# Layer-1 coefficients in one transfer a block, x stationary in the mixing, layer-2 input by selection tables

## The chip, the cores and the metric

One Trainium2 chip, all 8 cores, one image of the batch on each core, with no exchange between them. The metric is device time in microseconds of the slowest core; the kernel before takes 333.79 us (median of 3 runs, 333.6 to 335.77).

## The reference, cut to what matters

```python
def _L0_conv_ref(x, coeff_real, coeff_imag, proj):       # R, modes 32 x 32, Cin; proj 32 x 32
    Wc = jnp.einsum('or,rijc->oijc', proj, coeff_real) + 1j * jnp.einsum('or,rijc->oijc', proj, coeff_imag)
    x_ft = jnp.fft.rfftn(x, axes=(-2, -1))
    out_modes = jnp.einsum('bcij,oijc->boij', x_ft[:, :, :m1, :m2], Wc[:, :m1, :m2, :])
...
    x = x + _L0_conv_ref(_gn(x), L0_conv_coeff_real, L0_conv_coeff_imag, L0_conv_proj)
    x = x + _L1_conv_ref(_gn(x), L1_conv_w1_real, L1_conv_w1_imag, L1_conv_w2_real, L1_conv_w2_imag)
```

x is 8 x 32 x 512 x 512 in float32 (32 MB a core). Each layer normalizes groups of two channels, takes a few low modes of the 2-D Fourier transform, mixes the 32 channels mode by mode with complex coefficients, transforms back and adds the result to x. Layer 1 has 32 x 32 modes (8 MB of coefficients, the same for all cores); layer 2 has 12 x 12 modes at either end of one axis (2.25 MB).

## The kernel before, in words

Every core works in five stages, each engine with an instruction list written out by hand, joined by semaphores.

First pass. SP loads 32 channels of 1 MB each (`load_x`, L357) into 21 slots of `xres`; a slot is used again when its channel has been read. TensorE makes the row transform of two channels at a time (`row_transform`, L404), turns the result (L418) and makes the column transform (L428); ScalarE copies between the steps and squares the even channels, VectorE squares the odd ones (L792). `take` (L446) sorts the modes into `spec`, for eight pairs of channels at a time.

Layer-1 mixing. The modes are worked through in eight blocks `b` of four rows of frequencies. `load_w0` (L340) brings a block's real and imaginary coefficients in eight transfers of 32 partitions x 4 KB, two quarters of the partitions from SP's queue and two from ScalarE's, into a ring of three slots of `xres` (11 to 13). SP's first three blocks stand in its queue right behind x and two arrays of layer-2 weights (L383); ScalarE issues its halves at the end of the first pass (L747 to L754). From the fourth block on, each load waits for the mixing of the block whose slot it takes. VectorE transposes each half of a block in 32 x 32 pieces (`turn_w0`, L832), GpSimd scales x into block-diagonal columns `xbd` (`scale_x`, L896; two buffers), and `mix` (L494) does 64 matmuls with the coefficients stationary and 8 columns of `xbd` moving. ScalarE moves the products out of PSUM (`products`, L708) to `ym`, for four, two and two blocks at a time. `added_spectra` (L506) adds the projected products to the own spectra in `sx`, from which the energies of the second normalization are summed (`energy`, L716; `totals`, L565).

Layer 2. Its input is the own spectra picked by 48 matmuls with the tables `arr` (`own_input1`, L479) plus the projected products (`added_input1`, L526, 21 calls), in `lin`; scaled into `prod` it meets the weights `w1` in 144 matmuls (`layer1`, L573). `inverse_input0` (L558) and `inverse_input1` (L586) put both layers' modes in `csb`.

Output. For each channel in `ORDER` TensorE makes rows (L593) and columns (L606), VectorE adds to x (L874), ScalarE splits off upper bits (L722) and issues the store (L728). 18 channels are still in `xres`; 14 are loaded once more by SP (`load_again`, L365): three into the ring's slots as the last mixes free them, two into `w1` behind layer 2, the rest as stores free their slots.

## Time and profile before

| | us |
|---|---|
| median of 3 runs | 333.79 |
| time of the profiled execution | 334.48 |
| span of its slowest core (core 2) | 332.7 |
| spans of the 8 cores | 324.4 to 332.7 |

A profile shows one execution on one core, from its first to its last instruction. Every engine works through its own list; "idle before" is put down to what released the engine at last, and the chain of waits follows the end of the program back through these releases. "issue" in it is time in which the engine waited for nothing that the profile shows. "PE" is TensorE's matmuls, "PEld" its weight loads, "DVE" VectorE, "ACT" ScalarE, "POOL" GpSimd, "SPq" and "ACTq" the engines as issuers of transfers. A float32 matmul shows as two entries, each with a weight load. The DMA share is the mean busy share of the core's 16 DMA engines.

### The profile page before, as it was taken

What the parts mean: (1) busy time and instruction counts of PE and PEld (TensorE: products, weight loads), DVE (VectorE), ACT (ScalarE), POOL (GpSimd) and SP (SyncE); (2) the same over time, 40 slices, a digit from 0 to 9 for tenths busy, and PEclk for the clock granted to TensorE, in tenths of its full rate; (3) what the DMA queues carried; (4) which work ended last, traced back from release to release, by engine and by line L of the source; (5) the groups of instructions that cost most, each with busy time, mean ns of one, the idle gap of its engine ahead of it and who ended that gap; (6) DMA issues with size and microseconds to landing.
All of it is one profiled execution on the core that took longest, in us unless ns stands there. A gap on an engine that the chain in (4) does not pass through costs nothing.

```text
span 332.7 us, 6109 instructions; the slowest of 8 cores (324.4 to 332.7 us)
## 1 busy us (share of the span) xinstructions
PE 238.9 (72%) x2554; PEld 134.7 (40%) x2554; DVE 166.9 (50%) x256; ACT 86.3 (26%) x172; POOL 23.4 (7%) x44
## 2 busy tenths in 40 slices
PE   0769997989988772643745899999999779994000
PEld 0224443436434262643644735555554445552000
DVE  0223523523532204835410149999999679997000
ACT  2246855545755321000000111121212021210000
POOL 2000000000000005344510000000000000000000
PEclk9979999999999787555555569999999979998555
DMA  7999999999999999548956079999999999999995
GB/s 216 320 343 336 346 342 336 353 338 347 339 324 289 197 212 192 149 110 214 255 170 217 4 252 226 286 293 348 328 331 334 330 392 345 346 352 350 349 357 217
DMA packets 15435, 94.65 MB, mean 284 GB/s; under 512 B 2480, under 2 KB 2608, under 8 KB 5552
## 3 DMA queue, kind: packets, MB, share of 16 engines
q1 hardware_dynamic: 8880, 55.33, 54.2%
q10 hardware_dynamic: 6528, 38.93, 35.7%
q8 instruction: 20, 0.33, 0.4%
q14 instruction: 7, 0.06, 0.1%
HBM read 60.70 MB, written 33.55 MB: 283 GB/s over the span
## 4 chain that ended last, share of the span: by engine, by line
DMA 25%; PE 22%; issue 19%; DVE 14%; SPq 10%; ACTq 1%; ACT 1%; DVEq 0%
DMA xres<-in_x_dram 21%; DVE xres L879 12%; SPq L363 10%; DMA xres<-n_L_conv_coeff_real_dram 4%; PE pa L500 4%; PE pb L602 3%; PE pa L413 3%; DVE gs L871 2%; PE m L580 1%; PE m L500 1%; PE t L616 1%; PE pb L560 1%; PE t L617 1%; PE pa L616 1%; PE m L616 1%
## 5 line engine op out<-in xcount | busy, mean ns | idle before, releaser
L413 PE MATMUL pa<-xres,const 128*64 128x512 f32 x256 | 66.7, 645 | 25.1 <-DMA xres<-in_x_dram 25.1
L800 DVE SCALAR_TENSOR_TENSOR junk_d<-xres 128x1024 bf16<-128x1024 f32 x32 | 39.2, 1225 | 73.5 <-DMA xres<-in_x_dram 72.9
L668 ACT ACTIVATE gs<-pb 128x512 fp32r<-128x512 f32 x32 | 19.4, 605 | 96.4 <-PE pa L617 27.1
L413 PEld LDWEIGHTS pa<-xres,const 128*64 128x64 f32 x256 | 17.8, 145 | 50.7 <-issue 50.5
L602 PE MATMUL pb<-spec,zall 112*32 112x512 f32 x256 | 37.4, 660 | 0.7 <-issue 0.7
L677 ACT ACTIVATE junk_a<-xres 128x1024 bf16<-128x1024 f32 x32 | 33.7, 1055 | 6.3 <-DMA xres<-in_x_dram 5.8
L836 DVE STREAM_TRANSPOSE xres<-xres 128x1024 f32<-128x1024 f32 x16 | 19.3, 1233 | 18.9 <-DMA xres<-n_L_conv_coeff_real_dram 14.8
L500 PE MATMUL pa<-xbd,xres 128*32 128x8 f32 x768 | 12.2, 202 | 21.2 <-issue 14.8
L879 DVE TENSOR_TENSOR xres<-t,xres 128x512 f32<-128x512 f32 x40 | 25.7, 684 | 1.5 <-PE t L617 1.3
L871 DVE TENSOR_TENSOR gs<-pb,gs 64x512 fp32r<-64x512 f32 x32 | 22.2, 694 | 7.8 <-ACT gs L668 6.9
L879 DVE TENSOR_TENSOR xres<-pa,xres 128x512 f32<-128x512 f32 x40 | 25.7, 684 | 0.3
L879 DVE TENSOR_TENSOR xres<-m,xres 128x512 f32<-128x512 f32 x40 | 25.7, 684 | 0.3
L433 PEld LDWEIGHTS pb<-const,turn 128*128 128x128 f32 x128 | 15.5, 191 | 14.0 <-issue 11.4
L901 POOL TENSOR_SCALAR xbd<-turn,sv 32x96 f32<-32x96 f32 x32 | 19.8, 619 | 19.1 <-PE pa L500 12.2
L616 PE MATMUL t<-ci_hi,gs 128*128 128x512 f32 x44 | 19.1, 433 | 2.5 <-DVE gs L871 2.0
L500 PEld LDWEIGHTS pa<-xbd,xres 128*32 128x32 f32 x768 | 11.4, 156 | 22.1 <-issue 15.5
L616 PE MATMUL pa<-ci_hi,gs 128*128 128x512 f32 x42 | 18.0, 429 | 2.7 <-DVE gs L871 2.2
L616 PE MATMUL m<-ci_hi,gs 128*128 128x512 f32 x42 | 17.7, 421 | 1.7 <-DVE gs L871 1.1
L433 PE MATMUL pb<-const,turn 128*128 128x64 f32 x128 | 17.7, 281 | 1.6 <-ACT turn L668 1.6
L617 PE MATMUL t<-ci_lo,gs 128*128 128x512 f32 x44 | 17.7, 403 | 0.0
L617 PE MATMUL pa<-ci_lo,gs 128*128 128x512 f32 x42 | 16.9, 403 | 0.0
L617 PE MATMUL m<-ci_lo,gs 128*128 128x512 f32 x42 | 16.5, 393 | 0.0
(106 smaller groups left out, 199.3 us busy)
## 6 DMA issues: line engine op xcount, KB each, us to landing
xres<-in_x_dram SPq DMA_DIRECT2D x44, 1024.0 KB, 31.4
out_dram<-xres ACTq DMA_DIRECT2D x28, 1024.0 KB, 28.8
xres<-n_L_conv_coeff_real_dram SPq DMA_DIRECT2D x16, 128.0 KB, 4.0
xres<-n_L_conv_coeff_imag_dram SPq DMA_DIRECT2D x16, 128.0 KB, 5.5
xres<-n_L_conv_coeff_real_dram ACTq DMA_DIRECT2D x16, 128.0 KB, 5.5
xres<-n_L_conv_coeff_imag_dram ACTq DMA_DIRECT2D x16, 128.0 KB, 5.8
w<-in_x_dram SPq DMA_DIRECT2D x2, 1024.0 KB, 8.7
out_dram<-xres ACTq DMA_DIRECT2D x4, 512.0 KB, 4.3
```

The source lines that it names most:

```text
L363: sp.dma_start(xbuf(c % NS), xv[c]).then_inc(s_x[c % NS], 16)
L413: last = nc.tensor.matmul(fa[s % 2][64 * i:64 * i + 64, :], con("row_dft", 64 * j, 64), xres[:, at:at + W], start=(j == 0), stop=(j == NJ ...
L433: last = nc.tensor.matmul(zb[:, 0:2 * K0], cols[:, P * w:P * w + P], con("col_dft", 64 * w, 64), start=(w == 0), stop=(w == NW - 1))
L500: last = nc.tensor.matmul(ymix[b][32 * j:32 * j + 32, at:at + 8], xres[:, w0_at(b, f) + C * kx:w0_at(b, f) + C * kx + C], view(xbd, 512 * ...
L602: last = nc.tensor.matmul(g_rows[q % 2][32 * t:32 * t + 32, :], lhs, row_inv[0:INV_K, H * (t % 2):H * (t % 2) + H], start=True, stop=True)
L616: nc.tensor.matmul(yb[u % NY], lhs, ci_hi[:, :], start=True, stop=False)
L617: nc.tensor.matmul(yb[u % NY], lhs, ci_lo[:, :], start=False, stop=True).then_inc(s_y, 1)
L677: nc.scalar.activation(junk_a[:, :].bitcast(BF16), xres[:, at:at + 1024], ACT.Square, accum_out=sq[:, NP * n + s:NP * n + s + 1]).then_inc ...
L800: nc.vector.scalar_tensor_tensor(junk_d[:, :].bitcast(BF16), xs, 1.0, xs, ALU.mult, ALU.mult, accum_out=sq[:, NP * (2 + n) + s:NP * (2 + n ...
L871: nc.vector.tensor_tensor(low, g_rows[q % 2][64:128, :], low.bitcast(FP32), ALU.subtract)\
L879: nc.vector.tensor_tensor(xs, yb[u % NY], xs, ALU.add).then_inc(s_add, 1)
L901: nc.gpsimd.tensor_scalar(view(xbd, 512 * (b % 2) + 4 * q, [[16, K0], [1, 3]], 32, 32 * q), view(xt, b, [[32, K0], [8, 3]], 32, 32 * q), s ...
```

## The change

The coefficients of a block come in two transfers, real and imaginary, each over all 128 partitions, all from SP's queue; frequency `8q + b` instead of `4b + q` belongs to quarter q of block b. The ring has five slots, two of them in the tile `w1`, so five blocks are asked for ahead and the weights of layer 2 are loaded behind the fifth mix. In `mix` x is now the stationary operand (32 columns of `xbd`) and 128 columns of coefficients move; a block takes 16 matmuls, whose result has the products of four frequencies beside each other, one quarter of them wanted. VectorE turns each block's result (`turn_products`), ScalarE picks the wanted pieces into `ym` (`products`), and ScalarE and GpSimd share the scaling of x. The own spectra are sorted with 9 matmuls instead of 32. The layer-2 input is made with tables: one matmul picks from the own spectra (`own1`), three from layer 1's modes in `csb` (`add1`, `add1_first`, `add1_swap`); VectorE turns the sum into `lin_t` and halves its first 32 columns. The last channel comes in two halves, VectorE squares both channels of the last pair, and the last pair's modes are taken by themselves. The second part of the constants has 1769 columns instead of 1548.

The diff, cut to its core:

```diff
 def freq(q, b):
-    return 4 * b + q
+    return 8 * q + b
...
 RING0, NR = 11, 3
...
+RING = [RING0, RING0 + 1, RING0 + 2, NS, NS + 1]
+HEAD = 5
...
 def ring(b):
-    return RING0 + b % NR
+    return RING[b % len(RING)]
...
-        ymix = [pa[:, 0:512]] * 4 + [m1[:, :]] * 2 + [pa[:, 512:1024]] * 2
+        ymix = [pb[:, 0:512], pb[:, 512:1024], m1[:, :], pa[:, 512:1024]]
+        inv0 = [pa[:, 0:512], pb[:, 0:512]]
...
-        def load_w0(eng, b, quads):
-
+        def load_w0(eng, b):
             for f, src in enumerate((coeff_re, coeff_im)):
-                for q in quads:
-                    eng.dma_start(view(xres, w0_at(b, f), [[1, K0 * C]], 32, 32 * q),
-                                  src[:, freq(q, b)].rearrange("r x c -> r (x c)")).then_inc(s_w0[b][f], 16)
-
-        W0_DMAS = 4 * 16
+                tile, at = w0_part(b, f)
+                part = bass.AP(tensor=src.tensor, offset=src.offset + b * K0 * C,
+                               ap=[[8 * K0 * C, 4], [K0 * K0 * C, 32], [1, K0 * C]])
+                eng.dma_start(tile[:, at:at + K0 * C], part).then_inc(s_w0[b][f], 16)
...
+                if c < C - 1:
+                    sp.dma_start(xbuf(c % NS), xv[c]).then_inc(s_x[c % NS], 16)
+                else:
+                    for n in range(2):
+                        part = slice(1024 * n, 1024 * n + 1024)
+                        sp.dma_start(xbuf(c % NS)[:, part], xv[c][:, part]).then_inc(s_last[n], 16)
...
-            load_w1(sp, (0, 1))
-            for b in range(NB):
-                if b < NR:
-                    used = (ring(b)) // 2 + 1
-                    sp.wait_ge(s_fa, used)
-                    sp.wait_ge(s_sqa, 2 * used)
-                    sp.wait_ge(s_sqd, 2 * used)
-                else:
-                    sp.wait_ge(s_mix, b - NR + 1)
-                load_w0(sp, b, (0, 1))
-                if b == NR - 1:
-                    sp.wait_ge(s_sqd, C)
-                    sp.dma_start(junk_d[:, :], col_inv).then_inc(s_ci, 16)
+            used = (RING0 + NR - 1) // 2 + 1
+            sp.wait_ge(s_fa, used)
+            sp.wait_ge(s_sqa, 2 * used)
+            sp.wait_ge(s_sqd, 2 * used)
+            for b in range(HEAD):
+                load_w0(sp, b)
+            sp.wait_ge(s_sqd, NSQ_D)
+            sp.dma_start(junk_d[:, :], col_inv).then_inc(s_ci, 16)
+            for b in range(HEAD, NB):
+                sp.wait_ge(s_mix, b - len(RING) + 1)
+                load_w0(sp, b)
+            sp.wait_ge(s_mix, len(RING))
+            load_w1(sp, range(4))
...
             def own_input1():
-                for kx in range(K1):
-                    for arr in range(4):
-                        last = nc.tensor.matmul(lin[32 * arr:32 * arr + 32, 24 * kx:24 * kx + 24],
-                                                view(spec, kx, [[K0, C]]),
-                                                con("arr" if kx else "arr0", 24 * arr, 24),
-                                                start=(kx == 0), stop=False, skip_group_check=True)
-                last.then_inc(s_lx, 1)
+                nc.tensor.matmul(lin[:, 0:K1 * C], con("own1"), spec[:, 0:K1 * C], start=True, stop=False,
+                                 skip_group_check=True).then_inc(s_lx, 1)
...
-            def mix(b):
-                pe.wait_ge(s_xbd, 4 * (b + 1))
-                for f in range(2):
-                    pe.wait_ge(s_tr, 2 * b + f + 1)
-                    for kx in range(K0):
-                        j, at = kx % 4, 64 * (kx // 4) + 8 * b
-                        last = nc.tensor.matmul(ymix[b][32 * j:32 * j + 32, at:at + 8],
-                                                xres[:, w0_at(b, f) + C * kx:w0_at(b, f) + C * kx + C],
-                                                view(xbd, 512 * (b % 2) + 16 * kx + 1 - f, [[4, 4], [1, 2]]),
-                                                start=(b in (0, 4, 6) and f == 0 and kx < 4), stop=(f == 1), skip_group_check=True)
-                last.then_inc(s_mix, 1)
+            def mix(b, f):
+                if f == 0:
+                    pe.wait_ge(s_xbd, 4 * (b + 1))
+                    pe.wait_ge(s_xbdp, 4 * (b + 1))
+                    if b >= 4:
+                        pe.wait_ge(s_turned, b - 3)
+                pe.wait_ge(s_tr, 2 * b + f + 1)
+                tile, at = w0_part(b, f)
+                for s in range(2):
+                    for g in range(4):
+                        xs = 512 * (b % 2) + 256 * f + 64 * g + 32 * s
+                        last = nc.tensor.matmul(ymix[b % 4][32 * g:32 * g + 32, P * s:P * s + P], xbd[:, xs:xs + 32],
+                                                view(tile, at + C * (16 * s + g), [[4 * C, 4], [1, C]]),
+                                                start=(f == 0 and s == 0), stop=(f == 1), skip_group_check=True)
+                if f:
+                    last.then_inc(s_mix, 1)
...
             def added_input1():
-                pe.wait_ge(s_ymq, 1)
...
-                for j in range(4):
-                    k0 = 1 if j == 0 else 0
-                    n, col, at = 3 - k0, 2 * K1 * (4 * k0 + j), 64 * k0
-                    add(rows_of(0, col, [[96, n], [1, 24]]), lhs(proj_bd, j),
-                        view(ym, at, [[64, n], [1, 24]]))
-                    add(rows_of(1, col, [[96, n], [2, K1]]), lhs(proj_neg, j),
-                        view(ym, at + 1, [[64, n], [2, K1]]))
-                    add(rows_of(1, col + 1, [[96, n], [2, K1]]), lhs(proj_bd, j),
-                        view(ym, at, [[64, n], [2, K1]]))
...
-                add(rows_of(1, 1, [[1, 1]]), cen, ym[0:32, 0:1]).then_inc(s_yl, 1)
+                pe.wait_ge(s_low1, 1)
+                nc.tensor.matmul(lin[:, 0:K1 * C], con("add1", 0, P, 64), csb[0:64, 0:K1 * C], start=False, stop=False,
+                                 skip_group_check=True)
+                nc.tensor.matmul(lin[:, 0:C], con("add1_first", 0, P, 64), csb[0:64, 0:C], start=False, stop=False,
+                                 skip_group_check=True)
+                nc.tensor.matmul(lin[:, 0:C], con("add1_swap", 0, P, 64), view(csb, 1, [[2, NP], [-1, 2]], 64),
+                                 start=False, stop=True, skip_group_check=True).then_inc(s_yl, 1)
...
+            turn_rows(NP - 2)
+            col_transform(NP - 2)
+            last_row_transform(NP - 1)
+            take(1, (0,))
             turn_rows(NP - 1)
+            take(1, (1,))
             col_transform(NP - 1)
-            take(1)
+            take(2)
             moments()
-            own_spectra()
-            mix(0)
-            own_input1()
...
+            for b in range(NB):
+                for f in range(2):
+                    mix(b, f)
+                if b == 0:
+                    own_spectra()
+                    own_input1()
+                    own_energy()
+                if b == 4:
+                    pe.wait_ge(s_ym, 8)
+                    added_spectra(0, 4)
+                if b == NB - 1:
+                    pe.wait_ge(s_ym, 14)
+                    added_spectra(4, 7)
+                    totals(0)
+            pe.wait_ge(s_ym, 16)
+            added_spectra(7, 8)
+            inverse_input0(range(0, 4))
+            totals(1)
+            inverse_input0(range(4, 6))
             added_input1()
-            mix(5)
-            mix(6)
-            pe.wait_ge(s_ym, 4)
-            added_spectra(4, 6)
-            mix(7)
-            pe.wait_ge(s_ym, 6)
-            added_spectra(6, 8)
-            inverse_input0(range(0, 3))
-            totals()
-            inverse_input0(range(3, 8))
+            inverse_input0(range(6, 8))
...
+            def scale_x(b):
+                for q in range(2):
+                    for f in range(2):
+                        act_in, act_out = xt_of(q, b, f), xbd_of(q, b, f)
+                        copy(act_out, act_in, sv[32 * q:32 * q + 32, 7:8]).then_inc(s_xbd, 1)
...
-            def products(b0, b1):
-
-                act.wait_ge(s_mix, b1)
-                n = b1 - b0
-                copy(view(ym, 64 + 8 * b0, [[64, 7], [1, 8 * n]]),
-                     ymix[b0][:, 64:512].rearrange("p (k c) -> p k c", c=64)[:, :, 8 * b0:8 * b1]).then_inc(s_ym, 1)
-                copy(ym[:, 8 * b0:8 * b1], ymix[b0][:, 8 * b0:8 * b1], con("first_half")).then_inc(s_ym, 1)
+            def products(b):
+                act.wait_ge(s_turned, b + 1)
+                at = 256 * (b % 2)
+                copy(view(ym, 8 * b, [[256, 2], [64, 4], [1, 8]]), view(turned, at, [[P, 2], [40, 4], [1, 8]]))\
+                    .then_inc(s_ym, 1)
+                act.wait_ge(s_ym, 2 * b + 1)
+                copy(ym[:, 8 * b:8 * b + 8], turned[:, at:at + 8], con("first_half")).then_inc(s_ym, 1)
...
-            load_w1(act, (2, 3))
-            copy_cols(NP - 1)
-            act.wait_ge(s_sqd, C)
-            load_w0(act, 0, (2, 3))
-            copy_halves(NP - 1)
-            load_w0(act, 1, (2, 3))
+            s = NP - 1
...
+            scale_x(0)
+            scale_x(1)
+            for b in range(NB):
+                if b == 1:
+                    act.wait_ge(s_xsel, 1)
+                    energy(0, 0, NB).then_inc(s_ex, 1)
+                if b >= 1:
+                    products(b - 1)
+                if b + 2 < NB:
+                    act.wait_ge(s_mix, b + 1)
+                    scale_x(b + 2)
...
+            def turn_products(b):
+                dve.wait_ge(s_mix, b + 1)
+                if b >= 2:
+                    dve.wait_ge(s_ym, 2 * (b - 1))
+                nc.vector.transpose(turned[:, 256 * (b % 2):256 * (b % 2) + 256], ymix[b % 4][:, 0:256])\
+                    .then_inc(s_turned, 1)
+            def input1():
+                dve.wait_ge(s_yl, 1)
+                nc.vector.transpose(lin_t[:, :], lin[:, 0:K1 * 32]).then_inc(s_lint, 1)
+                dve.wait_ge(s_lint, 1)
+                nc.vector.tensor_scalar(lin_t[:, 0:32], lin_t[:, 0:32], 0.5, None, ALU.mult).then_inc(s_lint, 1)
...
             for b in range(NB):
                 turn_w0(b)
-                if b == NR:
-                    dve.wait_ge(s_take, 2)
+                if b:
+                    turn_products(b - 1)
+                if b == 3:
+                    dve.wait_ge(s_take, 3)
...
+            input1()
...
             def scale_x(b):
-                if b >= 2:
-                    pool.wait_ge(s_mix, b - 1)
-                for q in range(4):
-                    part = slice(32 * q, 32 * q + 32)
-                    nc.gpsimd.tensor_scalar(view(xbd, 512 * (b % 2) + 4 * q, [[16, K0], [1, 3]], 32, 32 * q),
-                                            view(xt, b, [[32, K0], [8, 3]], 32, 32 * q), sv[part, 7:8], None,
-                                            ALU.mult).then_inc(s_xbd, 1)
+                for q in range(2, 4):
+                    for f in range(2):
+                        nc.gpsimd.tensor_scalar(xbd_of(q, b, f), xt_of(q, b, f), sv[32 * q:32 * q + 32, 7:8], None,
+                                                ALU.mult).then_inc(s_xbdp, 1)
```

SP's queue, from the last loads of x to the second loads; first of the kernel before (names: `w` is the tile of layer-2 weights, `junk_d` takes the column table, `spec` the row table):

```order
L363 DMA xres<-in_x_dram 128x2048 x30
L353 DMA w<-in_L_conv_w_real_dram 32x4608
L353 DMA w<-in_L_conv_w_imag_dram 32x4608
L345 DMA xres<-in_L_conv_coeff_real_dram 32x1024 x2
L345 DMA xres<-in_L_conv_coeff_imag_dram 32x1024 x2
L345 DMA xres<-in_L_conv_coeff_real_dram 32x1024 x2
```

The same place in the changed kernel:

```order
L411 DMA xres<-in_x_dram 128x1024 x2
L391 DMA xres<-in_L_conv_coeff_real_dram 128x1x1024
L391 DMA xres<-in_L_conv_coeff_imag_dram 128x1x1024
L391 DMA xres<-in_L_conv_coeff_real_dram 128x1x1024
L391 DMA xres<-in_L_conv_coeff_imag_dram 128x1x1024
```

The layer-2 weights no longer stand ahead of the coefficients; ten coefficient transfers of 128 rows follow x directly, then the column table, the other six, the four weight transfers and the row table.

VectorE's list in the mixing, of the kernel before (`turn` is the transposed spectra, `xres` the coefficients):

```order
L830 STREAM_TRANSPOSE turn<-spec 128x1024
L836 STREAM_TRANSPOSE xres<-xres 128x1024 x8
L847 MEMSET zall 48x640
L849 SCALAR_TENSOR_TENSOR sv<-t,sv 128x1
L852 TENSOR_TENSOR ci_lo<-junk_d,ci_hi 128x512
L836 STREAM_TRANSPOSE xres<-xres 128x1024 x8
L855 TENSOR_SCALAR st<-t,sv 128x1
L860 TENSOR_SCALAR prod<-t,st 64x144x2
```

The end of the same list in the changed kernel, from the last block's coefficients to layer 2 (`junk_a` holds the turned products):

```order
L913 STREAM_TRANSPOSE xres<-xres 128x1024 x2
L919 STREAM_TRANSPOSE junk_a<-m 128x256
L919 STREAM_TRANSPOSE junk_a<-pa 128x256
L949 TENSOR_SCALAR st<-t,sv 128x1
L925 STREAM_TRANSPOSE lin_t<-t 128x384
L927 TENSOR_SCALAR lin_t<-lin_t 128x32
L955 TENSOR_SCALAR prod<-lin_t,st 64x144x2
L959 TENSOR_TENSOR ci_lo<-junk_d,ci_hi 128x512
```

A turn of the products stands behind each later block's coefficients, and two instructions stand between the second normalization's sum and `prod`.

## Rows read from the trace of the kernel before

**Rows 1.** The page: its head and part 1 (busy us, share, instructions).

```profile
span 332.7 us, 6109 instructions; the slowest of 8 cores (324.4 to 332.7 us)
...
PE 238.9 (72%) x2554; PEld 134.7 (40%) x2554; DVE 166.9 (50%) x256; ACT 86.3 (26%) x172; POOL 23.4 (7%) x44
```

**Rows 2.** The page, part 2: 40 slices of 8.3 us each.

```profile
DMA  7999999999999999548956079999999999999995
GB/s 216 320 343 336 346 342 336 353 338 347 339 324 289 197 212 192 149 110 214 255 170 217 4 252 226 286 293 348 328 331 334 330 392 345 346 352 350 349 357 217
```

**Rows 3.** The chain of waits in order of time: start us, us, what.

```profile
74.55 35.86 DMA xres<-in_x_dram
...
119.36 12.66 DMA xres<-n_L_conv_coeff_real_dram
...
139.48 0.86 PE pa L500 x56
140.34 2.84 issue
143.19 1.90 PE pa L500 x96
...
148.95 4.18 issue
...
175.81 3.36 issue
...
184.50 3.75 PE m L580 x217
```

**Rows 4.** DMA view: packets, code queue, issues (count, KB each, us to landing).

```profile
DMA packets 15435, 94.65 MB, mean 284 GB/s; under 512 B 2480, under 2 KB 2608, under 8 KB 5552
...
q8 instruction: 20, 0.33, 0.4%
...
xres<-in_x_dram SPq DMA_DIRECT2D x44, 1024.0 KB, 31.4
...
xres<-n_L_conv_coeff_real_dram SPq DMA_DIRECT2D x16, 128.0 KB, 4.0
...
proj_in<-in_L_conv_proj_dram SPq DMA_DIRECT2D x1, 4.0 KB, 11.3
```

**Rows 5.** Stretches: us, busy us of each engine, PEclk, DMA share, GB/s.

```profile
8.30:99.60 91.30, 78.39 (x398) 34.59 (x398) 34.53 (x56) 50.42 (x104) 0.00 (x0) 0.98 1.00 338
...
122.00:132.00 10.00, 4.99 (x76) 4.26 (x74) 2.56 (x6) 1.29 (x3) 3.87 (x7) 0.67 0.95 191
134.00:160.00 26.00, 13.06 (x716) 12.36 (x709) 14.36 (x15) 1.20 (x3) 11.76 (x21) 0.50 0.66 162
...
174.00:176.00 2.00, 1.32 (x99) 1.37 (x92) 0.00 (x0) 0.43 (x2) 0.00 (x0) 0.50 0.94 377
```

**Rows 6.** Groups by shape, 113 to 200 us: busy us, mean ns | idle before.

```profile
L836 DVE STREAM_TRANSPOSE xres<-xres 128x1024 f32<-128x1024 f32 x16 | 19.3, 1233 | 18.9 <-DMA xres<-n_L_conv_coeff_real_dram 14.8 <-DMA xres<-n_L_conv_coeff_imag_dram 4.2
```

**Rows 7.** Timeline: start us, us, engine, line, operation.

```profile
122.49 1.91 PE L457 MATMUL m<-zall,const 128*128 128x256 f32 x4
...
126.12 1.93 DVE L830 STREAM_TRANSPOSE turn<-spec 128x1024 f32<-128x1024 f32 x1
...
160.17 1.09 PE L518 MATMUL m<-ym,proj_bd 128*128 128x224 f32 x2
...
165.06 0.27 ACT L668 ACTIVATE ym<-m,const 128x16 f32<-128x16 f32 x1
...
172.24 0.49 ACT L718 ACTIVATE junk_s<-m 128x384 bf16<-128x384 f32 x1 [6.91 <-PE m L523]
...
181.16 1.02 PE L569 MATMUL t<-se,const 128*128 128x1 f32 x4
...
182.11 2.39 PE L560 MATMUL pb<-proj_bd,ym 128*64 128x128 f32 x10
...
183.18 0.52 ACT L668 ACTIVATE prod<-t,st 64x288 f32<-64x288 f32 x1 [3.02 <-POOL st L928]
```

More of the change, by code:

```diff
@@ L151 @@
 HALF = NP // 2
+TAKES = [0, HALF, NP - 1, NP]
+NSQ_D = C + 2
 NY = 6
@@ L170, in loads_before @@
     slot = SLOT[q]
-    first = len([c for c in range(C) if slot < NS and c % NS == slot])
+    first = sum(transfers(c) for c in range(C) if slot < NS and c % NS == slot)
     return first + len([n for n in range(NKEPT, q) if SLOT[n] == slot])
@@ L210, in two_layers @@
         xt = turn
+        turned = junk_a
         spec = sb("spec", 1024)
@@ L411, in row_transform, with last_row_transform @@
                     for i in range(2):
-                        at = (2 * s + i) % NS * W_WIDTH + W * j
-                        last = nc.tensor.matmul(fa[s % 2][64 * i:64 * i + 64, :], con("row_dft", 64 * j, 64),
-                                                xres[:, at:at + W], start=(j == 0), stop=(j == NJ - 1))
+                        last = row_part(s, i, j)
                 if half:
                     last.then_inc(s_fa, 1)
+            def last_row_transform(s):
+                pe.wait_ge(s_rows, s - 1)
+                pe.wait_ge(*loaded(2 * s))
+                for n in range(2):
+                    pe.wait_ge(*loaded(2 * s + 1, half=n))
+                    for j in (2 * n, 2 * n + 1):
+                        for i in range(2):
+                            last = row_part(s, i, j)
+                last.then_inc(s_fa, 1)
             def turn_rows(s):
@@ L619, in _ @@
             pe.wait_ge(s_soon, 16)
-            for s in range(NP):
+            for s in range(NP - 1):
                 row_transform(s, 0)
@@ L734, in store @@
                     act.dma_start(ov[ORDER[q]][:, part], xbuf(slot)[:, part]).then_inc(s_out[slot], 16)
-            for s in range(NP):
+            for s in range(NP - 1):
                 squares(s)
@@ L775, in _ @@
             act.wait_ge(s_zero, 1)
-            copy(view(prod, 0, [[4, K1 * K1], [1, 2]], 64), view(lin, 0, [[2, K1 * K1], [1, 2]], 64), st1[0:64, 1:2])\
-                .then_inc(s_prod, 1)
-            for n in range(2):
-                act.wait_ge(s_cst, n + 1)
-                copy(csb[0:64, 512 * n:512 * n + 512], pb[0:64, 512 * n:512 * n + 512]).then_inc(s_csb, 1)
+            copy(view(prod, 0, [[48, K1], [4, K1], [1, 2]], 64), view(lin_t, 0, [[32, K1], [2, K1], [1, 2]], 64),
+                 st1[0:64, 1:2]).then_inc(s_prod, 1)
@@ L781, in _ @@
+            act.wait_ge(s_cst, 3)
+            copy(csb[0:64, 512:1024], inv0[1][0:64, :]).then_inc(s_csb, 1)
+            act.wait_ge(s_ci, 16)
+            act.wait_ge(s_turned, NB)
+            act.wait_ge(s_ym, 2 * NB)
+            copy(ci_hi[:, :], junk_d[:, :]).then_inc(s_cih, 1)
             upper_bits(0)
```

301 lines of the change are left out of this document (159 added, 142 removed).

## Prediction

> **What bounds the kernel now.** I read the head of the page and its slices first, then the chain of waits in order of time, then the view of DMAs and the stretches. TensorE is busy 72% of a span of 332.7 us, but in three stages with different limits [rows 1, 2]. Up to 110.4 us the chain is one long transfer of x [rows 3]: the first pass runs at the pace of its loads, 338 GB/s with the DMA share at 1.00 [rows 5]. From about 193 us to the end the DMA line of the slices is full again: 32 MB of stores and 14 MB of second loads. Between them lies a valley of some 75 us in which the slices fall to 110 to 270 GB/s and at one place to 4 [rows 2]; a gain must come from there, and whatever lengthens the valley moves the last stage out unchanged. Two things set the valley's pace. First the coefficients of layer 1: the chain waits 12.66 us for their first block [rows 3], and while only they arrive the queues move 191 GB/s at a share of 0.95, later 162 at 0.66 [rows 5]. Second TensorE's own code: after 56 matmuls of L500 it waits 2.84 us for nothing that the profile shows, and again 4.18 us later [rows 3], although the block's transposes and xbd were ready. The queue named "instruction" brought 20 packets of 16 KB [rows 4], and TensorE has 2 x 2554 matmuls and weight loads [rows 1], 255 to a packet; one old mix is 128 + 128 of them. So I read these waits as code arriving more slowly than it is used.
>
> **The parts, and what each costs.** The profiled execution took 334.48 us for its span of 332.7 (1.8 us lie around it); the median of the runs shown is 333.79, so the two agree within 0.2%. I add to 334.48.
>
> *End of the first pass.* The second table grows from 1548 to 1769 columns: 221 x 128 x 4 bytes = 113 KB, at 338 GB/s 0.3 us, on the path. The last image in two halves, its partner's squares on VectorE and the take in three pieces shorten what follows the last landing, by 0 to 3 us; this counts only if the coefficients are there, so in my forecast it is zero.
>
> *Coefficients.* Sixty-four transfers become sixteen. What matters is over how many DMA engines one is dealt. The packets under 512 bytes number 2480 [rows 4]: the view lists 153 transfers (44 + 28 + 64 + ... + 1), and 153 x 16 + the 32 rows of proj is exactly 2480. So each old transfer closes on all 16 engines; each has 32 or 128 rows outermost on both sides. The new source pattern is [4][32][1024] against 128 partitions, a case that no row shows. Bounds: 16 engines (a block of 2^20 bytes in 3.1 us at 338 GB/s), or one engine for each of the outermost four. I take four: a transfer that is cut along the outer count both sides share has only four pieces here. The Trainium skill, page "DMA: Bandwidth & Descriptors", section "Why a DMA increments its semaphore by 16 and not by 1", says that a transfer uses the largest number of engines up to 16 that divides the slowest count of both patterns, here 4; the trace agrees with the 16 of all old ones and can't show the 4. By that page's 27 GiB/s an engine a block would take 9.0 us, and the time would be some 346.
>
> An engine moved 338/16 = 21.1 GB/s in the full stream, and in the stretch where one second load had the queues nearly to itself 377/0.94/16 = 25.1 [rows 5]; the old coefficient rows, 4 KB like the new, reached 191/0.95/16 = 12.6 and 162/0.66/16 = 15.3. Four engines leave the memory free but have short rows, so I take the middle of the upper two, 23.1 (bounds 12.6 and 25.1). A block then takes 1.0486 MB/(4 x 23.1) = 11.35 us, eight take 90.8 (83.6 to 166). They stand behind x in one queue and start at 110.4 + 0.3; the column table between them is 256 KB, 0.8 us. Last landing: 202.3 us. The queue never runs dry: five blocks are asked for ahead, and the sixth to eighth wait for mixes 0 to 2, over by about 150.
>
> *Mixing.* Per block 64 matmuls of 8 columns become 16 of 128 columns: 64 of TensorE's entries with weight loads instead of 256, so the code waits go. VectorE gets a transpose of 128x256 per block beside two of 1.23 us [rows 6]: a quarter of the width and a start, 0.45; ScalarE and GpSimd share eight small scalings of x. Some 3 us a block, all beside an 11 us transfer. The old products waited behind ScalarE's DMA issues; those issues are gone.
>
> *Layer-2 weights.* They move behind mix 4 on SP's queue, whose later loads stand behind them. On the four busy engines they come after block 7: 2.36 MB/16 = 147 KB an engine, 6.4 us, so 208.7, before layer 2 needs them. If the cover went they would cost what they are late.
>
> *Tail from the last landing to layer 2.* Transpose 1.25 [rows 6]; then the waits in a row: products of block 6 turned 0.45, two ScalarE copies of 0.27, spectra of blocks 4 to 6 0.75 (between 1.09 for 224 columns and half of that), energy 0.49, two copies for block 7 0.55, its spectra 0.55, four inverse matmuls 1.9 (2.39 for ten entries), totals 0.5, two more 0.95, the three selection matmuls 1.9 (256 columns took 1.91 for four entries, so 384 take 1.4 for two, and 0.5 for the small ones), transpose of 384 columns 0.6, the half 0.16, prod 0.52 [rows 7]. With 0.54 for the first two copies that is 9.9, and 0.8 for ten handovers. Layer 2 starts at 202.3 + 1.25 + 10.7 = 214.3, against 184.5 [rows 3]: 29.8 later. Before, the same stretch took 9 us, 3.36 of them a code wait [rows 3]; its many small matmuls of layer-2 input are gone, but a copy, a transpose and a scaling now stand in line.
>
> *From layer 2 on* program and bytes are the same, so this stage moves as a whole. Sum: 334.5 + 29.8 = **364.3 us**.
>
> **Rivals.** (1) *All 16 engines serve the new transfers; not slower, but faster.* Then the five head blocks land by 126 and VectorE sets the pace: before, the spectra were turned at 128.05 [rows 7]; with up to 3 us less at the end of the first pass they are at some 125, the first block's transposes done at 127.6, then 2.9 us for each of seven more and 0.75 for a memset and a sum, 148.7; plus 10.7 gives 159.4, and 334.5 - 25.1 = 309.4 us (303 to 318). For it: the 128-partition transfers of the trace reach 338 GB/s and the coefficient rows are the stretch's limit now. Against it: the outer count of four. It decides as soon as a block takes under 3 us. The Trainium skill, page "Runtime: NRT & Kernel Launch", section "Instruction fetch mechanics", calls the crossing of a 16 KiB block of code mostly hidden; the waits of 2.84 and 4.18 us don't agree. (2) *TensorE's waits aren't code and come again once a block.* In forecast and range they stay under 11 us of transfer; with 16 engines about 3 us a block, 24 in all, come back: 333 us, no change. (3) *Four engines, and short rows at the old pace.* At 12.6 GB/s a block takes 20.8 us, eight 166.4, the last landing at 277.9, and 364.3 + 75.6 = 440 us; at 17 it is 397. For it: the old coefficient rows never went faster than 15.3 an engine. Against it: those shared the queues with 16 engines' traffic and filled 32 partitions at a time.
>
> **How the numbers follow.** Four engines at 17 to 25 GB/s: 0.60, 357 to 397 us, my forecast at 364. Rival 1: 0.29. Rival 2: 0.04. Rival 3 (beyond 397): 0.07. The cases have both signs; the likeliest's own range is 354 to 392. The range that holds 8 in 10 reaches down into rival 1, 303 us, and up to 392, leaving out rival 3 and the fast end of rival 1. About 1% can be told from no change by a measurement of this kernel. Faster by over 1%: 0.30; within 1%: 0.04; slower: 0.66.
>
> **What would show it.** Right: packets under 512 bytes number 32 + 90 x 16 + 16 x 4 = 1536, where rival 1 gives 1728 (106 transfers); a DMA share near 0.25 and about 92 GB/s in the stretch between 111 and 200 us; VectorE's transposes waiting some 8 us a block for the coefficients; no "issue" waits of 2 us and more between the mixes; layer 2 at about 214 us, and from there to the end the same 148 us as before. Wrong: coefficient transfers that land 3 us apart and a full DMA share (rival 1), or blocks 20 us apart (rival 3).

## The result, and the profile after

The changed kernel takes 368.75 us (median of 4 runs, 368.35 to 369.0) against 334.11 us before: a ratio of 1.103, 95% interval 1.0985 to 1.1067, so slower. The forecast was 364.3 us, by four DMA engines. The profiled execution took 368.35 us for its span of 366.2. Of the five runs of the four-group kernel below one is slow (324.7 us, the cores of one die at a mean granted clock of 0.80 against 0.87), so its time is given as the median of the other four, and its profile, which is of that run, is read on core 0 of the other die.

The head of the page of the changed kernel, its first part, the slices and the packets:

```profile
span 366.2 us, 4255 instructions; the slowest of 8 cores (362.2 to 366.2 us)
...
PE 241.2 (66%) x1620; PEld 131.0 (36%) x1620; DVE 172.6 (47%) x270; ACT 98.1 (27%) x207; POOL 19.3 (5%) x43
...
DMA  7999999999972223222799542789999999999995
GB/s 192 322 339 333 346 344 339 346 342 331 326 248 106 106 106 122 105 103 107 167 155 245 118 140 79 280 296 279 333 328 320 335 344 374 355 347 346 356 351 226
DMA packets 14612, 94.64 MB, mean 258 GB/s; under 512 B 1536, under 2 KB 1664, under 8 KB 4864
...
q8 instruction: 13, 0.21, 0.2%
```

TensorE's matmuls fell from 2554 to 1620 and the packets of the queue "instruction" from 20 to 13 [rows 1, 4], and the time did not fall with them. The valley [rows 2] is longer: seven of the slices of 9.2 us from 110 us on read 103 to 122 GB/s with a share of 2 or 3 tenths. Packets under 512 bytes are exactly the 1536 that the forecast gave for four engines.

Stretches of the same trace (us; busy us of PE, PEld, DVE, ACT, POOL; granted clock, DMA share, GB/s):

```profile
111.00:165.00 54.00, 27.40 (x253) 19.75 (x250) 17.57 (x27) 15.82 (x46) 15.07 (x31) 0.65 0.27 108
180.00:200.00 20.00, 2.16 (x32) 1.25 (x32) 2.82 (x3) 0.56 (x2) 0.00 (x0) 0.50 0.99 192
```

Up to 165 us the share of 0.27 is about four engines of 16. From 180 us on it is 0.99, yet fewer coefficients arrive: 192 GB/s over 0.99 x 16 engines are 12.1 GB/s an engine. VectorE's timeline shows it: it turns each half (512 KB) as soon as it lands.

```profile
144.94 1.25 DVE L913 STREAM_TRANSPOSE w<-w 128x1024 f32<-128x1024 f32 x1 [3.77 <-DMA w<-n_L_conv_coeff_real_dram]
149.94 1.25 DVE L913 STREAM_TRANSPOSE w<-w 128x1024 f32<-128x1024 f32 x1 [3.75 <-DMA w<-n_L_conv_coeff_imag_dram]
...
175.80 1.25 DVE L913 STREAM_TRANSPOSE xres<-xres 128x1024 f32<-128x1024 f32 x1 [3.42 <-DMA xres<-n_L_conv_coeff_real_dram]
183.86 1.25 DVE L913 STREAM_TRANSPOSE xres<-xres 128x1024 f32<-128x1024 f32 x1 [6.82 <-DMA xres<-n_L_conv_coeff_imag_dram]
...
195.38 1.25 DVE L913 STREAM_TRANSPOSE xres<-xres 128x1024 f32<-128x1024 f32 x1 [9.94 <-DMA xres<-n_L_conv_coeff_real_dram]
203.67 1.25 DVE L913 STREAM_TRANSPOSE xres<-xres 128x1024 f32<-128x1024 f32 x1 [7.05 <-DMA xres<-n_L_conv_coeff_imag_dram]
```

The starts stand 5.00 us apart (149.94 - 144.94) while the coefficients travel alone; the last three halves took 203.67 - 175.80 = 27.9 us instead of 15.0. What stood behind them in the queue is in SP's timeline (start, length of the issue):

```profile
162.42 4.79 SPq L391 DMA_DIRECT2D xres<-n_L_conv_coeff_real_dram  x1
167.26 4.79 SPq L391 DMA_DIRECT2D xres<-n_L_conv_coeff_imag_dram  x1
172.10 4.76 SPq L396 DMA_DIRECT2D w<-in_L_conv_w_real_dram  x1
...
179.04 0.35 SPq L446 DMA_DIRECT2D spec<-in_table_dram  x1
179.43 7.20 SPq L422 DMA_DIRECT2D xres<-in_x_dram  x2
```

The view of line 396, the four transfers of layer-2 weights (issue ns min/median/max, first and last issue):

```profile
L396 SPq DMA_DIRECT2D w<-in_L_conv_w_real_dram x2: 422/2590/4757, 172.1 to 178.0; - x2
L396 SPq DMA_DIRECT2D w<-in_L_conv_w_imag_dram x2: 465/754/1044, 176.9 to 178.4; - x2
...
DMA to landing us min/median/max: 12.5/14.4/35.9
```

The two issues of 162.42 and 167.26 are the halves that VectorE got at 195.38 and 203.67. The weights were issued after them, from 172.10 to 178.45. The times to landing seem to say that most of the weights came in first, but they can't be read so: the four transfers count on one semaphore, 16 steps each, and the view takes every 16 steps for one landing. The kept trace has the single steps and packets. In four bursts from 181.9 to 193.5 us come 12 steps each, and the last 16 come from 203.3 to 214.3, as the last half ends (203.65). Of the weights' 128 rows of 18,432 bytes 96 start from 177.9 to 190.4 us, none for the next 9.6 us, and 32 from 200.0 on. That fits 12 engines that had nothing else to do, with eight rows each, and the four busy ones, which came to their eight rows each behind the halves.

So no weight transfer had landed whole before the halves, and yet they were slowed: a coefficient row of 4 KB took 159 ns on average from 163 to 177 us, and 407 ns from 179 to 191 us, while the weights moved on the other engines. Why a row takes longer then is not shown.

The end of the valley in the chain of waits (start, us, what):

```profile
167.26 36.39 DMA xres<-n_L_conv_coeff_imag_dram
203.67 1.25 DVE xres L913
...
208.88 1.90 PE pa L603 x8
...
216.22 2.40 PE m L622 x124
218.62 1.61 issue
220.23 2.12 PE m L622 x115
222.36 1.88 issue
224.24 0.53 PE m L622 x16
```

Layer 2 starts at 216.2 us instead of 184.5 [rows 3], 31.7 later. Of the 33.5 us that the span grew, 1.8 are left for everything after it.

### The profile page after: what moved, and what is told of

Same layout as the page of the kernel before. It is cut to its first block, busy times and chain, and to the rows that moved or that the text cites. A ratio compares the mean times of both kernels' runs of the same rounds, so it can differ in the third digit from the quotient of the medians.

```text
span 366.2 us, 4255 instructions; the slowest of 8 cores (362.2 to 366.2 us)
## 1 busy us (share of the span) xinstructions
PE 241.2 (66%) x1620; PEld 131.0 (36%) x1620; DVE 172.6 (47%) x270; ACT 98.1 (27%) x207; POOL 19.3 (5%) x43
## 2 busy tenths in 40 slices
DMA packets 14612, 94.64 MB, mean 258 GB/s; under 512 B 1536, under 2 KB 1664, under 8 KB 4864
## 4 chain that ended last, share of the span: by engine, by line
SPq 27%; DMA 26%; DVE 14%; issue 13%; PE 11%; ACT 1%; ACTq 0%; DVEq 0%
DMA xres<-n_L_conv_coeff_imag_dram 16%; SPq L391 16%; DVE xres L977 11%; DMA xres<-in_x_dram 9%; SPq L407 9%; PE pb L644 2%; DVE gs L969 1%; SPq L411 1%; PE m L622 1%; PE pa L454 1%; PE t L658 1%; PE t L659 1%; DVE xres L913 1%; PE pa L658 1%; PE m L658 1%
## 5 line engine op out<-in xcount | busy, mean ns | idle before, releaser
L861 DVE SCALAR_TENSOR_TENSOR junk_d<-xres 128x1024 bf16<-128x1024 f32 x34 | 41.7, 1225 | 69.9 <-DMA xres<-in_x_dram 69.1
L913 DVE STREAM_TRANSPOSE xres<-xres 128x1024 f32<-128x1024 f32 x12 | 14.7, 1235 | 43.2 <-DMA xres<-n_L_conv_coeff_real_dram 21.7
L724 ACT ACTIVATE junk_a<-xres 128x1024 bf16<-128x1024 f32 x30 | 31.6, 1055 | 9.1 <-DMA xres<-in_x_dram 8.7
L997 POOL TENSOR_SCALAR xbd<-turn,sv 32x64 f32<-32x64 f32 x32 | 16.0, 500 | 33.8 <-PE pb L566 21.2
L715 ACT ACTIVATE ym<-junk_a 128x64 f32<-128x64 f32 x8 | 2.0, 253 | 57.2 <-DVE junk_a L919 57.2
L715 ACT ACTIVATE turn<-pa 128x512 f32<-128x512 f32 x16 | 9.6, 597 | 25.7 <-PE pa L454 25.7
```

Of the source, the lines that this page charges most:

```text
L715: return nc.scalar.activation(dst, src, ACT.Copy, scale=scale)
L724: nc.scalar.activation(junk_a[:, :].bitcast(BF16), xres[:, at:at + 1024], ACT.Square, accum_out=sq[:, NP * n + s:NP * n + s + 1]).then_inc ...
L861: nc.vector.scalar_tensor_tensor(junk_d[:, :].bitcast(BF16), xs, 1.0, xs, ALU.mult, ALU.mult, accum_out=sq[:, col:col + 1]).then_inc(s_sqd, 1)
```

## The experiments

**One part undone: four groups of 32 partitions.**

```diff
-                part = bass.AP(tensor=src.tensor, offset=src.offset + b * K0 * C,
-                               ap=[[8 * K0 * C, 4], [K0 * K0 * C, 32], [1, K0 * C]])
-                eng.dma_start(tile[:, at:at + K0 * C], part).then_inc(s_w0[b][f], 16)
+                for q in range(4):
+                    part = bass.AP(tensor=src.tensor, offset=src.offset + (8 * q + b) * K0 * C,
+                                   ap=[[K0 * K0 * C, 32], [1, K0 * C]])
+                    eng.dma_start(tile[32 * q:32 * q + 32, at:at + K0 * C], part).then_inc(s_w0[b][f], 16)
...
```

> The changed kernel with each coefficient transfer cut into four, one for each group of 32 partitions, so that the outermost count on both sides is 32; all from SP. Theory (a transfer of outer count 4 keeps four of the 16 engines busy): all 16 work now; at the 191 GB/s that 32-partition transfers of the kernel before reached, a block takes 5.5 us, the last half lands at about 155 us, layer 2 starts near 168 and the time is about 319 us (309 if they run at full rate); packets under 512 bytes 32 + 90 x 16 + 64 x 16 = 2496. Rival A (the new mixing or its tail is what takes the time): within 1% of 369. Rival B (TensorE waits once a block for something other than code): about 333 us, with issue waits of 2 us and more between mixes.

Measured: 316.19 us, ratio to before 0.947 (0.941 to 0.952): 52.6 us less than the changed kernel by this edit. Packets under 512 bytes number 2496, as expected. TensorE's timeline on core 0 (span 313.7 us):

```profile
128.18 1.94 PE L567 MATMUL pb<-xres,xbd 128*32 128x128 f32 x32 [4.57 <-POOL xbd L998]
...
151.36 1.08 PE L567 MATMUL pa<-xres,xbd 128*32 128x128 f32 x32 [0.79 <-POOL xbd L998]
...
162.47 2.34 PE L623 MATMUL m<-prod,w 128*32 128x4 f32 x140 [0.57 <-ACT prod L716]
168.56 2.13 PE L623 MATMUL m<-prod,w 128*32 128x4 f32 x128 [3.76 <-issue]
172.02 0.52 PE L623 MATMUL m<-prod,w 128*32 128x4 f32 x20 [1.32 <-issue]
```

All eight blocks are mixed between 128.2 and 152.4 us, 3.0 us each, and VectorE's transposes no longer wait for a transfer. From 113 to 123 us, while the first blocks land, the queues move 291 GB/s at a share of 1.04 (the stretch below).

```profile
113.00:123.00 10.00, 8.25 (x46) 6.21 (x43) 1.03 (x5) 2.38 (x5) 0.00 (x0) 0.84 1.04 291
```

Rivals A and B fall: mixing and tail are not what took the time, and between the mixes no wait like the 2.84 and 4.18 us of before [rows 3] is left (the longest "issue" piece there is 1.05 us). Such waits did not vanish from the kernel: in layer 2 TensorE waits 3.76 us after 140 matmuls, and 1.32 us after exactly 128 more.

**Four transfers, but cut by columns.**

```diff
...
+                for n in range(4):
+                    part = bass.AP(tensor=src.tensor, offset=src.offset + b * K0 * C + 256 * n,
+                                   ap=[[8 * K0 * C, 4], [K0 * K0 * C, 32], [1, 256]])
+                    eng.dma_start(tile[:, at + 256 * n:at + 256 * n + 256], part).then_inc(s_w0[b][f], 16)
...
```

> The changed kernel with each coefficient transfer cut into four by columns: each has all 128 partitions and 256 of the 1024 elements of a row, so the outermost counts stay [4][32]. As many transfers as with four groups of partitions, and the same bytes. Theory (the outer count sets the number of engines): still four engines, so about 26 GB/s an engine at best, rows of 1 KB a little slower: 365 to 400 us, packets under 512 bytes 32 + 90 x 16 + 64 x 4 = 1728. Rival (it is one large transfer at a time that leaves engines idle, and four in flight fill them): 309 to 325 us.

Measured: 367.49 us (one run), with 1728 packets under 512 bytes. A stretch of it:

```profile
112.00:150.00 38.00, 19.00 (x172) 15.23 (x170) 11.12 (x16) 11.15 (x31) 11.05 (x23) 0.58 0.27 97
```

The share stays 0.27, though there are as many transfers as in the first experiment. Number and size of the transfers are not the cause; the outer count is. With rows of 1 KB the stretch moves 97 GB/s, against 108 with rows of 4 KB.

**Outer count two.**

```diff
...
+                for n in range(2):
+                    part = bass.AP(tensor=src.tensor, offset=src.offset + (16 * n + b) * K0 * C,
+                                   ap=[[8 * K0 * C, 2], [K0 * K0 * C, 32], [1, K0 * C]])
+                    eng.dma_start(tile[64 * n:64 * n + 64, at:at + K0 * C], part).then_inc(s_w0[b][f], 16)
...
```

> The changed kernel with each coefficient transfer cut into two of 64 partitions, pattern [2][32][1024]. Theory (outer count 2 gives two engines a transfer): if both halves go to the same two engines, 2 x 26 = 53 GB/s, a block 20 us, the last landing near 275 us and the time about 440 us; if the second half goes to two other engines, as the kernel changed, about 369 us; packets under 512 bytes 32 + 90 x 16 + 32 x 2 = 1536. Rival (more, smaller transfers fill more engines): under 350 us.

Measured: 444.88 us (one run), with 1536 packets under 512 bytes. A stretch of it:

```profile
150.00:190.00 40.00, 4.33 (x64) 2.50 (x64) 5.71 (x7) 3.87 (x12) 4.50 (x10) 0.50 0.13 53
```

A share of 0.13 is two engines of 16, and both halves of the partitions went to the same two: 53 GB/s is 26.5 an engine, as 108/4 = 27 with four. Together with the first two experiments this settles the step.

**The one transfer alone, in the kernel before.**

```diff
-                for q in quads:
-                    eng.dma_start(view(xres, w0_at(b, f), [[1, K0 * C]], 32, 32 * q),
-                                  src[:, freq(q, b)].rearrange("r x c -> r (x c)")).then_inc(s_w0[b][f], 16)
+                part = bass.AP(tensor=src.tensor, offset=src.offset + 4 * b * K0 * C,
+                               ap=[[K0 * C, 4], [K0 * K0 * C, 32], [1, K0 * C]])
+                eng.dma_start(view(xres, w0_at(b, f), [[1, K0 * C]]), part).then_inc(s_w0[b][f], 16)
...
```

> The kernel before with one edit alone: each block's half comes in one transfer from SP, pattern [4][32][1024] on 128 partitions (its own frequencies), instead of four of 32 partitions from SP and ScalarE. Mixing, tail and ring of three blocks stay old. Theory (this edit alone makes the slowdown): 105 GB/s as in the changed kernel, 10 us a block from about 118 us (layer-2 weights stand ahead), last landing near 198 and more by what the row table and second loads take, time 358 to 375 us; packets under 512 bytes 2480 - 64 x 16 + 16 x 4 = 1520. Rival A (the new mixing or tail costs the time): 334 us, as before.

Measured: 367.61 us (one run) against 333.80 for the kernel before in the same session, +33.8 us; packets under 512 bytes number 1520. A stretch of it:

```profile
130.00:170.00 40.00, 10.04 (x551) 9.46 (x555) 11.31 (x11) 1.17 (x3) 10.77 (x19) 0.50 0.28 110
```

This one edit makes the whole loss. (It moves ScalarE's halves to SP too; in the first experiment all pieces come from SP, without loss.) With the first experiment: all the others together are worth 333.80 - 316.19 = 17.6 us of gain.

**Who delays the last three halves.** Two kernels hold later traffic on SP until the last mix: one the row table and the second loads, the other the layer-2 weights too.

```diff
+            sp.wait_ge(s_mix, NB)
             sp.dma_start(row_inv[:, :], table[:, NCONST:NTABLE]).then_inc(s_inv, 16)
```

> The changed kernel, its row table and second loads of x held on SP until the last block is mixed; the layer-2 weights stay where they were. In the changed kernel the last three halves of the coefficients took 27.9 us instead of 15.0. Theory (traffic queued later is served beside the coefficients on the same four engines, byte for byte): of the 12.9 us lost some 6 belong to the 2.36 MB of weights (147 KB an engine at 26 GB/s), the rest to the table (1.3 us) and two second loads (2.5 us each); so the last half lands near 197 instead of 203.7 and the time is about 362 us. Rival (the weights alone do it, with 32 partitions each): last landing still near 203, 368 us.

```diff
-            sp.wait_ge(s_mix, len(RING))
+            sp.wait_ge(s_mix, NB)
             load_w1(sp, range(4))
```

> The changed kernel, its layer-2 weights, row table and second loads of x all held on SP until the last block is mixed. Theory (later traffic is what slows the last three halves): they keep 4.99 us each, the last lands near 191; the weights, asked for at about 193, need 7 to 13 us, so layer 2 starts at 204 to 206 instead of 216.2, and the time is 356 to 360 us. Rival (the last blocks are slow for a reason of their own, memory or addresses): the last landing stays near 203, and the weights come late on top: 370 us or more.

VectorE's timeline, without table and second loads (core 4):

```profile
176.92 1.25 DVE L914 STREAM_TRANSPOSE xres<-xres 128x1024 f32<-128x1024 f32 x1 [3.41 <-DMA xres<-n_L_conv_coeff_real_dram]
185.37 1.25 DVE L914 STREAM_TRANSPOSE xres<-xres 128x1024 f32<-128x1024 f32 x1 [7.20 <-DMA xres<-n_L_conv_coeff_imag_dram]
195.27 1.25 DVE L914 STREAM_TRANSPOSE xres<-xres 128x1024 f32<-128x1024 f32 x1 [8.33 <-DMA xres<-n_L_conv_coeff_real_dram]
200.26 1.25 DVE L914 STREAM_TRANSPOSE xres<-xres 128x1024 f32<-128x1024 f32 x1 [3.74 <-DMA xres<-n_L_conv_coeff_imag_dram]
```

And with the weights held too (core 1), with TensorE's start of layer 2:

```profile
185.24 1.25 DVE L913 STREAM_TRANSPOSE xres<-xres 128x1024 f32<-128x1024 f32 x1 [3.42 <-DMA xres<-n_L_conv_coeff_real_dram]
190.23 1.25 DVE L913 STREAM_TRANSPOSE xres<-xres 128x1024 f32<-128x1024 f32 x1 [3.75 <-DMA xres<-n_L_conv_coeff_imag_dram]
...
206.92 2.38 PE L622 MATMUL m<-prod,w 128*32 128x4 f32 x140 [4.72 <-DMA w<-in_L_conv_w_imag_dram]
```

With everything held all halves keep 5.0 us, and the last lands at 190.2; the rival (blocks slow by themselves) falls. With the weights alone the last three halves take 200.26 - 176.92 = 23.3 us, so the weights cost 8.4 of the 12.9 (I had put 6 on them) and table and second loads the other 4.5. The theory's way of it, byte for byte on the same four engines, does not fit: in the run without table and second loads the weights' rows pause too, from 191.8 to 197.7 us by the kept trace, and the last half, beside no other load for most of its time, again takes 5.0 us (200.26 - 195.27). What is shown is that later traffic slows the halves, not how. As times, the two runs gave 368.36 and 361.61 us (one each). The second is a little above what was expected: layer 2 waits 4.72 us for weights that are late now. The first missed its 362: its slowest core ended at 366.3, with layer 2 begun at 212.8 and the last stage 3.5 us longer than in the changed kernel, while its other cores ended at 359.1 to 362.4. Of the 3.5 us, 1.8 are its two waits for nothing that the profile shows in layer 2 (3.89 and 1.41 us against 1.61 and 1.88); with one run I leave open what made the rest.

**What bounds the kernel with 16 engines.** Five kernels, all with the four groups of partitions. The first turns the coefficients of two blocks in VectorE's idle time ahead of the variance:

```diff
             wide_squares()
+            turn_w0(0)
             wide_means()
+            turn_w0(1)
             variance()
```

> The changed kernel with each coefficient transfer cut into four groups of 32 partitions, and with the coefficients of the first two blocks transposed before the variance and the spectra instead of after them, where VectorE stood idle. Theory (with all 16 engines at work VectorE's 2.4 us of transposes a block set the pace of mixing, 3 us a block): up to 4.8 us less than the run with the four groups alone, so 311 to 313 us. Rival (TensorE or the scalings set the pace, or the first two blocks have not landed by then): 315 us or more.

Measured: 315.53 us, ratio 0.947 (0.943 to 0.951): nothing gained. TensorE's timeline suggests why (core 1):

```profile
127.48 1.94 PE L567 MATMUL pb<-xres,xbd 128*32 128x128 f32 x32 [5.17 <-ACT xbd L716]
129.35 3.68 PE L541 MATMUL m<-const,spec 128*128 128x64 f32 x16
...
133.15 1.65 PE L547 MATMUL t<-spec,const 128*128 128x384 f32 x2
...
134.95 1.93 PE L567 MATMUL pb<-xres,xbd 128*32 128x128 f32 x32
```

Between the first and second mix TensorE does 5.5 us of work of its own, having waited 5.17 us before. So that work was put first:

```diff
             moments()
+            own_spectra()
+            own_input1()
             for b in range(NB):
...
-                if b == 0:
-                    own_spectra()
-                    own_input1()
+                if b == 1:
                     own_energy()
```

> The changed kernel with the four groups of 32 partitions, and TensorE's own spectra and own layer-2 input (18 + matmuls, 5.2 us) moved from behind the first mix to ahead of it, where TensorE waited 5.2 us for the scaled spectra. VectorE's order stays. With the early transposes alone VectorE waited 4.5 and 4.8 us for the first two mixes, and nothing was gained. Theory (those two mixes were late because TensorE's 5.2 us stood between them): with this alone VectorE's 2.8 us a block set the pace, so 2 to 4 us less than the four groups alone: 312 to 314 us. Rival (scalings on GpSimd, 2.3 us a block, or the layer-2 weights behind mix 4 set the pace): 315 to 317 us.

Measured: 313.71 us, ratio 0.941 (0.938 to 0.945), as the theory had it and the best of the study; its interval still touches that of the four groups alone. The next adds the early transposes and a lead of two blocks:

```diff
...
+            turn_w0(0)
...
+            turn_w0(1)
...
+            turn_w0(2)
+            for b in range(3, NB + 2):
+                turn_products(b - 3)
+                if b < NB:
+                    turn_w0(b)
...
```

> As the run with the spectra ahead of the first mix, and VectorE turns the coefficients of the first two blocks before the variance and of every later block two blocks ahead of the mixes it waits for. Theory (transposes, products and mixes of different blocks now overlap, so a block takes 2.2 to 2.4 us instead of 3.0): the last mix ends near 146 instead of 152 us, and the time is 308 to 311 us. Rival (the next limit is the landing of the layer-2 weights, asked for after the fifth mix, or a code wait of TensorE): 312 us or more, with layer 2 waiting for its weights.

Measured: 314.76 us, ratio 0.945 (0.941 to 0.949): a miss. The last half landed at 147.6 us (core 1), and SP spent 11.7 us on the 24 issues of the last three blocks, in this stretch:

```profile
129.00:140.80 11.80, 4.64 (x130) 3.60 (x130) 8.69 (x10) 7.67 (x24) 9.84 (x21) 0.91 1.02 220
```

The engines were busy all through it (a share of 1.02). The 0.53 that the next expectation gives is not this run's: it is the share of the run with the four groups alone, from 130 to 140 us. Two more kernels give half of these issues to ScalarE:

```diff
...
+                if b + HEAD < NB:
+                    load_w0(act, b + HEAD, (1,))
...
```

> As the run in which VectorE turns two blocks ahead, with the imaginary halves of blocks 5 to 7 asked for by ScalarE instead of SP. There SP needed 11.7 us for the 24 issues of these blocks (129.0 to 140.8) while the DMA share was 0.53, and the last half landed at 147.7. Theory (SP's issues are the limit now): the last half lands near 143 and the time is 309 to 312 us. Rival (the weights and the second loads, which also move up, take the engines, or ScalarE's copies wait behind its issues): 314 us or more, as before.

> As the run with the spectra ahead of the first mix and VectorE's order unchanged, with the imaginary halves of blocks 5 to 7 asked for by ScalarE instead of SP. Theory (SP's issues limit here too): 310 to 312 us. Rival: 313 to 315 us, as without it.

Measured: 315.52 us (ratio 0.948, 0.946 to 0.950) and 316.82 us (0.951, 0.948 to 0.953): no better, and with the second slower. My theory of SP's issues falls, as the share of 1.02 should have told me. In the first of them VectorE turned the last half at 149.0 us (core 7) and 151.4 (core 0), and not at 143: in its chain of waits a piece issued by ScalarE at 137.1 takes 11.88 us to land. The weights leave SP a little earlier here (139.5 us on core 7, against 141.0 before) and are in flight beside it, which would explain this by the slowing seen above; no run here holds them back in this version, so that is not shown.

## Why the prediction was right

*Coefficients.* The step that decided, four engines because of an outer count of four, was right: 1536 packets, a share of 0.27, and the experiments with outer counts of 2, 4 and 32. The Trainium skill, page "DMA: Bandwidth & Descriptors", section "Why a DMA increments its semaphore by 16 and not by 1", gives this rule; the traces agree, by 2, 4 and 16 engines. The Trainium skill, same page, section "Specifications", gives an engine some 27 GiB/s (29 GB/s); the 26.2 GB/s measured below are less.

Two terms inside this step were mis-sized and nearly cancel. I took 23.1 GB/s an engine; 524,288 bytes in 5.0 us over four are 26.2, above my upper bound of 25.1, so a block took 10.0 us and not 11.35 (eight blocks: 11 us too many). And I put the cost of later traffic for the coefficients at nothing. "On the four busy engines they come after block 7" was right as to the order: by the kept trace those engines come to the weights only at 200.0 us. But the weights on the other twelve engines, then table and second loads, slowed the rows of the last three halves, which lost 12.9 us. The last landing at 203.65 against 202.3 is therefore a hit by luck; held apart, it comes at 190.2.

*End of the first pass.* The spectra were turned at 125.5 us (128.05 before [rows 7]), up to 3 us earlier as bounded, and hidden by the coefficients as forecast.

*Mixing.* Hidden, as said. With 16 engines it shows: 3.0 us a block against 2.9 in my first rival.

*Layer-2 weights.* In time for layer 2, as forecast, though the last of the four landed 35.9 us after its issue, at about 214 and not at 208.7; their price, 8.4 us of delay for the coefficients, was missing.

*Tail.* From the last half's landing to layer 2 12.6 us, where I had 12.0.

*From layer 2 on.* 150.0 us from its start to the end of the span, 148.2 before. Two waits for nothing that the profile shows, 1.61 and 1.88 us, stand where there was one of 0.88 us. They part the matmuls into 140, 128 and 20 (timeline of the four groups): 128 with their 128 weight loads are 256 entries, one more than the 255 that I counted to a packet of code. The traces show more of it. Counted along TensorE's recorded instructions, all its waits of 0.8 us and more that are put down to "issue", with neither a matmul nor a weight load at work, stand a multiple of 256 apart: at the 1468th, 1724th, 1980th, 2236th, 2492nd, 3004th, 3260th, 3516th and 4028th in the kernel before, whatever that instruction does, and at the 1980th and 2236th in the changed kernel and in that with the four groups. So they belong to places in the program. That the fetching of code makes them is still a reading, as no experiment changed the code alone. The Trainium skill, page "Runtime: NRT & Kernel Launch", section "Instruction fetch mechanics", has the crossing of a block of code mostly hidden; if these waits are such crossings, it isn't hidden here, by up to 4.8 us in the run with early transposes.

*The rivals.* The first, with all 16 engines, was worked out at 309.4 us (303 to 318); made true by the four groups it gave 316.19. On core 0 layer 2 starts 3.1 us later than worked out there (162.5 against 159.4), and the stretch from there to the end is 3.0 us longer than before (151.2 against 148.2), with such waits of 5.08 us against 0.88. The second (the waits come back once a block) fell with that run: between its mixes TensorE has none. The third (12.6 GB/s an engine) fell too: fewer engines are each faster than the 21.1 of the full stream, not slower.

## What to carry to other kernels

Before merging transfers, look at the outermost counts of both patterns: a merged transfer whose outer count is 4 keeps four of 16 engines busy, however many partitions and bytes it has, and four small ones with 32 rows outermost moved 291 GB/s here instead of 108. A DMA share stuck at a simple fraction (0.27, 0.13) in a stretch that waits for data is the mark of it. And a transfer queued later is not free, even where it comes behind: what it moved on idle engines stretched a row of the earlier one from 159 to 407 ns here. So hold back what is not needed yet, but not too long: with everything held, layer 2 waited 4.72 us for its weights.

## What was not expected of the hardware

- Traffic on other engines slows an engine: with the weights on the other twelve, a coefficient row took 407 ns instead of 159, though the rows of the weights on the busy four came only later.
- Transfers that share a semaphore land by engines and not one by one: 48 of the weights' 64 steps had come by 193.5 us, and the first of the others came 9.8 us later.
- With several transfers ahead of it, SP's issue of a half over four engines lasts 4.79 us, close to the 5.0 us in which a half lands, and everything behind it in SP's program waits; an issue of 32 partitions takes 0.42 us when nothing holds it. That is not special to four engines: in the kernel before SP took 58.65 us for 19 issues of 1 MB of x over 16 engines, 3.1 us each.
- One engine moved 26.2 GB/s with two or four at work, 21.1 with all 16 on x [rows 5], and 12.1 with all 16 at work from 180 to 200 us.
- TensorE's long waits for nothing that the profile shows stand a multiple of 256 of its instructions apart, in both kernels.
